# A short, growing lead for token-row gathers, and a pace for the second layer's returned gathers

## The chip, the cores and the metric

One Trainium2 chip, one NeuronCore. The metric is the device time of one execution in microseconds (us). TensorE, VectorE, ScalarE and GpSimd (PE, DVE, ACT and POOL in the profile) and the DMA queues that SyncE (SP) and GpSimd fill run side by side and are held together by semaphores alone, written out by hand.

## The reference

Tokens x (2 x 1024, width 256, f32) pass a mixture-of-experts layer, an attention layer and the same mixture-of-experts layer with the same weights again. What is computed:

```python
x = x + 0.5 * ffn(layernorm(x))          # layer 0 here
x = x + lightning_attention(layernorm(x))
x = x + 0.5 * ffn(layernorm(x))          # layer 1 here

# ffn: softmax over 32 experts, the 3 best of 8 groups, then the 6 best experts of a token
scores = softmax(x @ gate_weight.T)
group_mask = top3_of_8_groups(max over each group of 4)
topk_weight, topk_idx = top_k(where(mask, scores, 0), 6)
topk_weight = topk_weight / (topk_weight.sum() + 1e-20)
y = sum over chosen e of topk_weight * (silu(x @ w1[e].T) * (x @ w3[e].T)) @ w2[e].T
return y + (silu(x @ sw1.T) * (x @ sw3.T)) @ sw2.T       # shared expert
```

## The kernel before

There are 2,048 tokens (16 blocks of 128), six experts for each, so 12,288 token rows. They are sorted by expert; with each expert's share padded to whole tiles of 128 they fill at most ST = 128 tiles, which are worked on in NQ = 64 **pairs**. Unpadded they are NB = 96 gathers of 128 rows, that is NP = 48 pairs of gathers. `ffn(f)` runs the mixture layer, f = 0 first and f = 1 last; attention lies between.

One layer's loop over pairs, engine by engine:

- POOL gathers normalized token rows with indirect DMAs out of a table in HBM, two gathers for a pair, into one of eight row buffers (L436 to L444, the **token-row gathers**).
- PE transposes the rows of pair q+2 (L1028, which counts `e_xp`), multiplies pair q with its experts' up weights (`up`, L1038, which counts `e_h`), transposes the product of pair q-1 (L1053) and multiplies pair q-2 with the down weights (`down`, L1061, which counts `e_yp`). Only the first 48 pairs of the loop have something to transpose.
- DVE and ACT carry results between PSUM and SBUF; SP stores each two pairs of results in the slot table in HBM (L357) and counts `s_there`.

Then the results must come back to their tokens: for each of the six choices k and each block i of 128 tokens, an indirect DMA gathers 128 result rows out of the slot table (L473, the **returned gathers**). Layer 0 returns two choices here, 32 gathers, and the other four while attention runs. Layer 1 returns all six, 96 gathers numbered g = 0 to 95, choice 5 (the lowest tiles) first. ACT scales a pair of them into PSUM (L582) and DVE adds it to x (L889); choices 5 to 2 are waited for whole, 16 gathers at a time, and the last two choices by quarters of 4 gathers. The shared expert's matmuls (L946, L959) of layer 1 run after the loop, beside this. Eight stores of x end the kernel.

What sets the order: POOL works its queue strictly in the order written: all 96 token-row gathers of a layer, then the returned gathers. Waits in it before the change:

- A token-row gather of pair q waits until PE has transposed pair q minus AHEAD: the lead is 4 pairs in layer 0 and 8 in layer 1 (L437).
- Every fourth returned gather reads a register and waits until SP has stored the tiles that it reads (`stored`, L446).
- A returned gather waits until the buffer that it overwrites is free: in layer 1 g = 12 to 27 go into the row buffers and wait for transposes (L461), g = 28 on go into weights of the experts that are done (L463, `e_h` and `e_yp` of pair 48), g = 46 on for pair 56 (L466), g = 61 on for the end of the loop (L469).
- In layer 0 alone there is a **pace** (L471): returned gather g, g even, waits until `up` of 48 + g/2 pairs is done.

Of the kernel before, what the change touches and what calls it, by code (L numbers as in the profile page):

```python
# [16 lines left out]
NT = T // P  # L17
# [11 lines left out]
NQ = ST // 2  # L29
NB = T * TOPK // P  # L30
NP = NB // 2
# [6 lines left out]
EDGE = 8  # L38
EARLY_PAIRS, MAXIMA_AT = 14, 4
AHEAD = 4, 8  # L40
FILLS, FILL = 6, 8
EARLY = 2
GONE, DONE = 6, 7
REST = TOPK - EARLY
ADDS = REST + EARLY - 1
RY = 2
PACED = NQ - NT
RA = 2 * RY
KEEP = 28
RO = 4  # L50
# [34 lines left out]
def hold(eng, sem, value, held):  # L85

    eng.wait_ge(sem, value)
    eng.sem_inc(held, 1)  # L90
# [23 lines left out]
def program(nc, x_in, w13_in, w2_in, gate_in, sw13_in, sw2_in, wqkv_in, wg1_in, wg2_in, wo_in, nw_in,  # L114
            const_in, turn_in, out, table, y_table, columns_table):
    ctx = ExitStack()
    with ctx:
# [3 lines left out]
        def sem(name):  # L121
            return ctx.enter_context(nc.semaphore(name))
# [14 lines left out]
        def c(name, a=0, b=None):  # L137
# [8 lines left out]
        e_xp, e_in, e_xt, e_h, e_s, e_g, e_gp, e_gt, e_yp, e_y = (  # L146
            sem(f"e_{n}") for n in ("xp", "in", "xt", "h", "s", "g", "gp", "gt", "yp", "y"))
# [23 lines left out]
        def inverse_root(chp, out, value, ready):  # L171

            n = out.shape[1]
            chp(nc.gpsimd.tensor_tensor(out, value, eps_ln[:, 0:n], ALU.add))
            nc.gpsimd.tensor_tensor(out, out, half[:, 0:n], ALU.pow).then_inc(ready, 1)
# [37 lines left out]
        def moe(f, combine, share, ring, area, sw13, sw2):  # L213
# [7 lines left out]
            with ExitStack() as mem:  # L221
# [87 lines left out]
                done, read = f * NQ, f * NP  # L309

                def v3(ap, k):
                    return ap.rearrange("p (t k) -> p t k", k=k)
# [11 lines left out]
                with nc.Block() as block:  # L324
# [81 lines left out]
                    @block.gpsimd  # L406
                    def _(pool):
                        if f == 0:
                            nc.gpsimd.memset(half[:, :], -0.5).then_inc(s_half, 1)
                            chp(nc.gpsimd.memset(eps_ln[:, :], LN_EPS))  # L410

                        def sentinels():

                            if f == 0:
                                for k in range(NG - TOPG):
                                    value = -3.1e38 - 5e36 * k
                                    nc.gpsimd.memset(low[:, k:k + 1], value)
                                    last = nc.gpsimd.memset(v3(group, PADG)[:, :, NG + k:NG + k + 1], value)
                                    if k < PADE - E:
                                        last = nc.gpsimd.memset(v3(val, PADE)[:, :, E + k:E + k + 1], value)  # L420
                            else:
                                for padded, pad, n in ((group, PADG, NG), (val, PADE, E)):
                                    last = nc.gpsimd.tensor_copy(v3(padded, pad)[:, :, n:pad],
                                                                 low[:, 0:pad - n].unsqueeze(1).broadcast_to([P, NT, pad - n]))
                            nc.gpsimd.memset(ones[:, :], 1.0)
                            nc.gpsimd.memset(most[:, :], 0.0)
                            nc.gpsimd.memset(ones16[:, :], 1.0).then_inc(s_low, 1)

                        sentinels()
                        for k in range(NT // 2 if f == 0 else 0):  # L430
                            pool.wait_ge(s_var, 2 * k + 2)
                            inverse_root(chp, rs[:, 2 * k:2 * k + 2], v3(mv[:, :], 2)[:, 2 * k:2 * k + 2, 1], s_rstd)

                        pool.wait_ge(s_st, 80)
                        pool.wait_ge(s_slots, 1)
                        for q in range(NP):  # L436
                            if q >= AHEAD[f]:  # L437
                                pool.wait_ge(e_xp, read + q - AHEAD[f] + 1)
                            for a in range(2):
                                t = 2 * q + a  # L440
                                pool.indirect_dma_start(  # L441
                                    out=rows[q % RX][:, a * H:(a + 1) * H], out_offset=None, in_=table,
                                    in_offset=bass.IndirectOffsetOnAxis(ap=slots[:, t:t + 1], axis=0)
                                ).then_inc(s_rows[q % RX], 16)  # L444

                        def stored(k, q):  # L446

                            at = k * (NT // 4) + q
                            end = pool.value_load(last_of_column[at:at + 1, 0:1], min_val=1, max_val=ST)  # L449
                            hold(pool, s_there, end if f else end + 4, s_held)  # L450

                        pool.wait_ge(s_known, 2)
                        for n in range(columns):
                            k = TOPK - 1 - n
                            for i in range(NT):
                                g = n * NT + i
                                if i % 4 == 0:
                                    stored(k, i // 4)
                                if f == 0 and g == 0:
                                    pool.wait_ge(e_xp, NP)  # L460
                                if f == 1 and KEEP - NT <= g < KEEP and g % 2 == 0:  # L461
                                    pool.wait_ge(e_xp, read + NP - RX + (g - KEEP + NT) // 2 + 1)
                                if g == (KEEP if f else NT):  # L463
                                    pool.wait_ge(e_h, done + GONE * NT // 2)
                                    pool.wait_ge(e_yp, done + GONE * NT // 2)
                                if f == 1 and g == KEEP + len(spared):  # L466
                                    pool.wait_ge(e_h, done + NQ - EDGE)
                                    pool.wait_ge(e_yp, done + NQ - EDGE)
                                if f == 1 and g == ENDED:  # L469
                                    pool.wait_ge(e_yp, done + NQ)  # L470
                                if f == 0 and g % 2 == 0 and PACED + g // 2 <= NQ:  # L471
                                    pool.wait_ge(e_h, PACED + g // 2)
                                pool.indirect_dma_start(  # L473
                                    out=returned[g % len(returned)], out_offset=None, in_=y_table,
                                    in_offset=bass.IndirectOffsetOnAxis(
                                        ap=combine[:, i * TOPK + k:i * TOPK + k + 1], axis=0)
                                ).then_inc(s_back[n] if n < WHOLE else s_last[n - WHOLE][i // 4], 16)

                    @block.scalar
                    def _(act):  # L480
# [51 lines left out]
                        def columns_of(t, n):  # L532

                            _, values = nc.values_load_multi_w_load_instructions(
                                which[0:1, bass.ds(t + ST, n)], engines=[mybir.EngineType.Activation], min_val=0,
                                max_val=RR * P - 1, skip_runtime_bounds_check_because="within the ring")
                            return list(values)
# [378 lines left out]
                    def _(pe):  # L916
# [98 lines left out]
                        def experts_of(t, n):  # L1015

                            _, values = nc.values_load_multi_w_load_instructions(
                                which[0:1, bass.ds(t, n)], engines=[mybir.EngineType.PE], min_val=0, max_val=E - 1,
                                skip_runtime_bounds_check_because="at most the last expert")
                            return list(values)  # L1020
# [950 lines left out]
```

## Time and profile before

| | us |
|---|---|
| three runs | 809.05, 801.54, 800.12; median 801.54 |
| profiled execution | 807.87 |
| its span, first to last instruction | 806.1 |

| engine | busy us | share of the span |
|---|---|---|
| PE | 730.3 | 91% |
| DVE | 508.6 | 63% |
| POOL | 451.9 | 56% |
| ACT | 400.5 | 50% |

Layer 1's loop over pairs lasts from about 541 to 750 us of the span; what follows to 806.1 is called the tail here. A busy share is a mean over stages with different limits, so it says little; a timeline row gives the start, the duration, the engine, the line, what is written from what, how many instructions are merged, and in brackets how long the engine was idle before and what released it. "issue" means that it waited for nothing that the profile shows.

### The profile page before, as it was taken

To read this page: it belongs to the slowest core of one execution; us is meant where nothing else is said; L and a number is where in the kernel's file an instruction comes from. 1 tells how busy PE (TensorE), PEld (TensorE's weight loads), DVE (VectorE), ACT (ScalarE), POOL (GpSimd) and SP (SyncE) were. 2 spreads that over 40 slices of the span, in tenths; PEclk is the share of its full clock that TensorE was granted. 3 is DMA by queue.
4 is the path that set the end of the run, shared out by engine and by line. 5 is a ranking of instruction groups with operands and counts; after the bars stand their busy time and mean duration, and the time that the engine had idled before them with its cause. 6 is when DMAs were issued, how large, how long until landed. Compare 5 with 4: busy or idle time off the path is not lost. (4 is left out here: it accounts for less than half of the span.)

```text
span 806.1 us, 16209 instructions
## 1 busy us (share of the span) xinstructions
PE 730.3 (91%) x4554; PEld 589.9 (73%) x4555; DVE 508.6 (63%) x1391; ACT 400.5 (50%) x895; POOL 451.9 (56%) x479
## 2 busy tenths in 40 slices
PE   5888899999999998699999988279999999999896
PEld 5647788888888845577777777157888888888453
DVE  5685597444432257799999982965974444322686
ACT  2243344444455522366666643153544445555886
POOL 4002766555506645688887461027777554777774
PEclk9988899999999999899999995557999999999998
DMA  6792467654426664222222000904555444667735
GB/s 207 274 424 107 126 224 269 223 193 162 157 89 200 242 219 128 79 80 80 81 82 78 2 1 19 346 27 127 183 182 176 161 158 146 193 202 234 236 105 169
DMA packets 43654, 128.79 MB, mean 160 GB/s; under 512 B 8496, under 2 KB 16848, under 8 KB 40784
## 3 DMA queue, kind: packets, MB, share of 16 engines
q1 hardware_dynamic: 25168, 77.76, 25.8%
q0 software_dynamic: 18432, 50.36, 21.5%
q8 instruction: 29, 0.48, 0.3%
q14 instruction: 25, 0.20, 0.1%
HBM read 78.80 MB, written 49.28 MB: 159 GB/s over the span
## 5 line engine op out<-in xcount | busy, mean ns | idle before, releaser
L441 POOL DMA_INDIRECT held<-token_table,slots x192 | 185.4, 966 | 183.2 <-DVE slots L731 88.6
L1038 PE MATMUL bank<-w,xt 128*128 x1024 | 246.1, 384 | 0.0
L1038 PEld LDWEIGHTS bank<-w,xt 128*128 128x128 f32 x1024 | 189.5, 193 | 23.7 <-issue 0.3
L790 DVE TENSOR_TENSOR mids<-mids,bank 128x256 f32<-128x256 f32 x128 | 53.7, 419 | 169.8 <-ACT mids L522 169.8
L1061 PE MATMUL bank<-w,mids 128*128 x512 | 131.6, 380 | 0.0
L522 ACT ACTIVATE mids<-bank 128x256 f32<-128x256 f32 x128 | 49.2, 384 | 116.2 <-PE bank L1038 116.2
L545 ACT COPY xt<-ring 128x256 f32 x256 | 91.3, 407 | 23.8 <-DVE ring L780 23.7
L1061 PEld LDWEIGHTS bank<-w,mids 128*128 128x128 f32 x512 | 87.4, 190 | 7.1 <-issue 0.4
L780 DVE COPY ring<-bank 128x512 f32 (+1 forms) x96 | 66.3, 690 | 39.7 <-PE bank L1028 39.1
L473 POOL DMA_INDIRECT w<-slot_table,combine x72 | 68.1, 946 | 24.4 <-issue 22.0
L204 POOL DMA_INDIRECT ring<-slot_table,combine x64 | 65.2, 1020 | 27.1 <-issue 17.4
L1028 PE MATMUL bank<-const,held 128*128 128x128 f32 x384 | 60.5, 282 | 11.4 <-DMA held<-token_table,slots 8.6
L1028 PEld LDWEIGHTS bank<-const,held 128*128 128x128 f32 x384 | 49.4, 146 | 23.0 <-issue 8.4
L1251 POOL TENSOR_TENSOR root_a<-power_a,half 128x17 f32<-128x17 f32 (+2 forms) x20 | 51.6, 2579 | 18.3 <-DVE power_a L1694 12.6
L530 ACT COPY gT<-bank 128x512 f32<-128x512 f32 x64 | 37.5, 586 | 45.7 <-PE bank L1061 45.7
L530 ACT COPY ey<-bank 128x512 f32<-128x512 f32 x64 | 37.5, 586 | 43.2 <-PE bank L1061 43.2
L797 DVE COPY mids<-bank 128x256 f32<-128x256 f32 x128 | 53.4, 417 | 0.4 <-PE bank L1053 0.4
L1053 PE MATMUL bank<-const,mids 128*128 128x128 f32 x256 | 49.0, 273 | 0.0
L473 POOL DMA_INDIRECT held<-slot_table,combine x32 | 30.2, 945 | 29.8 <-PE bank L1038 22.2
L1053 PEld LDWEIGHTS bank<-const,mids 128*128 128x128 f32 x256 | 35.8, 141 | 13.2 <-DVE mids L790 0.5
L1712 DVE SCALAR_TENSOR_TENSOR ring<-bank,own_a 128x512 f32<-128x512 f32 x64 | 39.7, 682 | 0.8 <-PE bank L1364 0.6
L889 DVE TENSOR_TENSOR x<-x,bank 128x512 f32<-128x512 f32 x48 | 32.3, 686 | 9.2 <-ACT bank L582 6.1
(247 smaller groups left out, 1160.1 us busy)
## 6 DMA issues: line engine op xcount, KB each, us to landing
slot_table<-gT SPq DMA_DIRECT2D x32, 512.0 KB, 2.7
slot_table<-ey SPq DMA_DIRECT2D x32, 512.0 KB, 3.0
w<-in_w SPq DMA_DIRECT2D x12, 1024.0 KB, 17.1
slot_table<-w SPq DMA_DIRECT2D x6, 1024.0 KB, 5.6
held<-token_table,slots POOLq DMA_INDIRECT x192, 2.8
x<-in_x SPq DMA_DIRECT2D x4, 512.0 KB, 6.1
token_table<-held SPq DMA_DIRECT2D x4, 512.0 KB, 2.9
held<-in_turn SPq DMA_DIRECT2D x4, 512.0 KB, 3.5
```

Source lines behind the costliest of these rows:

```text
L204: nc.gpsimd.indirect_dma_start(out=back[j % RB][:, k * H:(k + 1) * H], out_offset=None, in_=y_table, in_offset=bass.IndirectOffsetOnAxis(a ...
L441: pool.indirect_dma_start(out=rows[q % RX][:, a * H:(a + 1) * H], out_offset=None, in_=table, in_offset=bass.IndirectOffsetOnAxis(ap=slots ...
L473: pool.indirect_dma_start(out=returned[g % len(returned)], out_offset=None, in_=y_table, in_offset=bass.IndirectOffsetOnAxis(ap=combine[:, ...
L530: nc.scalar.copy(y[u // 2][:, u % 2 * 2 * H:(u % 2 + 1) * 2 * H], bY[u % 2][:, :]).then_inc(e_y, 1)
L545: last = nc.scalar.copy(xt[u % 2][:, a * H:(a + 1) * H].rearrange("p (k i) -> p k i", k=KC), blocks[:, :, bass.ds(column[a], P)])
L780: last = nc.vector.tensor_copy(blocks[:, :, bass.ds(at, 2 * P)].rearrange("p k (a i) -> p k a i", a=2), new)
L790: nc.vector.tensor_tensor(two(eg[u % 2][:, :]), two(es[u % 2][:, :]), part(u, 1), ALU.mult).then_inc(e_g, 1)
L797: nc.vector.tensor_copy(egT[u % 2][:, :], bG[u % 2][:, 0:2 * P]).then_inc(e_gt, 1)
L1028: last = nc.tensor.transpose(bX[u % 2][:, a * H + k * P:a * H + (k + 1) * P], rows[u][:, a * H + k * P:a * H + (k + 1) * P], ident)
L1038: last = nc.tensor.matmul(bH[u % 2][:, a * 2 * I:(a + 1) * 2 * I], xt[u % 2][:, a * H + k * P:a * H + (k + 1) * P], w13[:, bass.ds(expert[ ...
L1053: last = nc.tensor.transpose(bG[u % 2][:, a * P:(a + 1) * P], eg[u % 2][:, a * I:(a + 1) * I], ident)
L1061: last = nc.tensor.matmul(bY[u % 2][:, a * H:(a + 1) * H], egT[u % 2][:, a * I:(a + 1) * I], w2[:, bass.ds(expert[a] * H, H)], start=True, ...
```

## The change

The lead of the token-row gathers is no longer constant: it is 3 pairs for q = 0 to 5 and grows by one for every six pairs, up to the old value (4 in layer 0 from q = 6 on; in layer 1: 4 from q = 6, 5 from 12, 6 from 18, 7 from 24, 8 from 30 on). And the pace now holds in layer 1 too, with its own start: returned gather g, g even and at most 48, waits until `up` of 40 + g/2 pairs of layer 1 is done.

```diff
@@ -38,13 +38,14 @@
 AHEAD = 4, 8
+NEAR, NEARER = 3, 6
...
-PACED = NQ - NT
+PACED = NQ - NT, NP - AHEAD[1]
@@ -434,8 +435,9 @@
                         for q in range(NP):
-                            if q >= AHEAD[f]:
-                                pool.wait_ge(e_xp, read + q - AHEAD[f] + 1)
+                            ahead = min(AHEAD[f], NEAR + q // NEARER)
+                            if q >= ahead:
+                                pool.wait_ge(e_xp, read + q - ahead + 1)
@@ -468,8 +470,8 @@
-                                if f == 0 and g % 2 == 0 and PACED + g // 2 <= NQ:
-                                    pool.wait_ge(e_h, PACED + g // 2)
+                                if g % 2 == 0 and PACED[f] + g // 2 <= NQ:
+                                    pool.wait_ge(e_h, done + PACED[f] + g // 2)
```

No instruction moves past another; POOL's queue only has other waits. The first place is the start of layer 1's token-row gathers on POOL, from q = 0. Before:

```order
L441 DMA held<-token_table,slots 128x256 [waits s_slots_1,s_st_1]
L441 DMA held<-token_table,slots 128x256 x15
L441 DMA held<-token_table,slots 128x256 [waits e_xp]
L441 DMA held<-token_table,slots 128x256
L441 DMA held<-token_table,slots 128x256 [waits e_xp]
```

And with the change:

```order
L443 DMA held<-token_table,slots 128x256 [waits s_slots_1,s_st_1]
L443 DMA held<-token_table,slots 128x256 x5
L443 DMA held<-token_table,slots 128x256 [waits e_xp]
L443 DMA held<-token_table,slots 128x256
L443 DMA held<-token_table,slots 128x256 [waits e_xp]
```

Six gathers (three pairs) are issued without a wait instead of sixteen; from q = 3 on each pair waits for `e_xp`.

The second place is POOL's returned gathers of layer 1 from g = 44 to 62, where the last paced ones stand (`lastcol` is the register read of `stored`, `w` and `ring` are the buffers written). Before:

```order
L473 DMA w<-slot_table,combine 128x256 [waits s_there_1]
L473 DMA w<-slot_table,combine 128x256
L473 DMA w<-slot_table,combine 128x256 [waits e_yp,e_h]
L473 DMA w<-slot_table,combine 128x256
L449 TENSOR_LOAD lastcol
L449 ISA x2
L473 DMA w<-slot_table,combine 128x256 [waits s_there_1]
L473 DMA ring<-slot_table,combine 128x256 x3
```

And with the change:

```order
L475 DMA w<-slot_table,combine 128x256 [waits s_there_1,e_h]
L475 DMA w<-slot_table,combine 128x256
L475 DMA w<-slot_table,combine 128x256 [waits e_h,e_yp]
L475 DMA w<-slot_table,combine 128x256
L451 TENSOR_LOAD lastcol
L451 ISA x2
L475 DMA w<-slot_table,combine 128x256 [waits s_there_1,e_h]
L475 DMA ring<-slot_table,combine 128x256 x3
```

Every even gather up to g = 48 (the seventh row here) has `e_h` among its waits; the 47 gathers behind it keep the waits that they had.

## Rows read from the trace of the kernel before

**Rows 1.** The chain that ended last, in order of time: start us, us, what

```profile
748.69 3.01 DMA slot_table<-ey
...
752.06 0.95 POOL ring L473
...
795.84 4.28 DMA w<-slot_table,combine
800.13 0.48 ACT bank L582
...
801.83 0.69 DVE x L889
```

**Rows 2.** Timeline of POOL, returned gathers of layer 1: g = 4, 12, 48

```profile
682.07 0.94 POOL L473 DMA_INDIRECT more<-slot_table,combine  x1 [6.09 <-SPq L365]
...
692.04 0.94 POOL L473 DMA_INDIRECT held<-slot_table,combine  x1 [0.30 <-issue]
...
737.04 0.95 POOL L473 DMA_INDIRECT w<-slot_table,combine  x1 [0.30 <-issue]
```

**Rows 3.** Timeline of PE, layer 1: `up` of pairs 46 and 63, and what follows

```profile
697.16 1.89 PE L1038 MATMUL bank<-w,xt 128*128 x8
...
745.07 1.89 PE L1038 MATMUL bank<-w,xt 128*128 x8
746.79 0.38 PE L1053 MATMUL bank<-const,mids 128*128 128x128 f32 x2
```

**Rows 4.** Timeline of POOL, layer 0: the last paced gather, g = 30

```profile
281.51 0.94 POOL L473 DMA_INDIRECT w<-slot_table,combine  x1 [0.61 <-PE bank L1038]
```

**Rows 5.** Timeline of PE, layer 0: what follows `up` of pair 62

```profile
281.07 0.38 PE L1053 MATMUL bank<-const,mids 128*128 128x128 f32 x2
```

**Rows 6.** Timeline of ACT in the tail

```profile
782.14 1.66 ACT L582 ACTIVATE bank<-w,share 128x256 f32<-128x256 f32 x4
...
795.99 1.67 ACT L582 ACTIVATE bank<-w,share 128x256 f32<-128x256 f32 x4 [0.37 <-DVE x L889]
800.13 1.67 ACT L582 ACTIVATE bank<-w,share 128x256 f32<-128x256 f32 x4 [2.48 <-DMA w<-slot_table,combine]
```

**Rows 7.** Returned gathers: the group in the stretch 753 to 806 us

```profile
L473 POOL DMA_INDIRECT w<-slot_table,combine x35 | 33.1, 946 | 10.7 <-issue 10.7
```

**Rows 8.** The source line L473: how long its gathers take to land

```profile
DMA to landing us min/median/max: 2.7/2.8/6.6
```

**Rows 9.** Timeline of POOL, layer 1's token-row gathers: q = 3, one beside DVE, q = 29

```profile
545.08 0.94 POOL L441 DMA_INDIRECT held<-token_table,slots  x1 [0.30 <-issue]
...
585.04 1.35 POOL L441 DMA_INDIRECT held<-token_table,slots  x1 [0.30 <-issue]
...
612.32 0.95 POOL L441 DMA_INDIRECT held<-token_table,slots  x1 [0.30 <-issue]
```

**Rows 10.** Timeline of PE, layer 1: transposes of pairs 0, 21 and 22

```profile
541.63 1.09 PE L1028 MATMUL bank<-const,held 128*128 128x128 f32 x4 [3.91 <-DMA held<-token_table,slots]
...
609.41 0.60 PE L1028 MATMUL bank<-const,held 128*128 128x128 f32 x4
...
612.66 0.60 PE L1028 MATMUL bank<-const,held 128*128 128x128 f32 x4
```

**Rows 11.** Timeline of POOL, layer 0: token-row gather q = 5; the first returned gather

```profile
87.61 0.95 POOL L441 DMA_INDIRECT held<-token_table,slots  x1 [0.30 <-issue]
...
239.87 0.95 POOL L473 DMA_INDIRECT held<-slot_table,combine  x1 [18.70 <-PE bank L1038]
```

**Rows 12.** Timeline of PE, layer 0: transpose of pair 2; two following `up`

```profile
84.05 1.09 PE L1028 MATMUL bank<-const,held 128*128 128x128 f32 x4 [1.39 <-issue]
...
234.36 1.89 PE L1038 MATMUL bank<-w,xt 128*128 x8
...
237.17 1.89 PE L1038 MATMUL bank<-w,xt 128*128 x8
```

**Rows 13.** Timeline of DVE, layer 1, beside the gather at 585.04

```profile
584.88 0.69 DVE L819 TENSOR_TENSOR more<-more 128x512 f32<-128x512 f32 x1
```

## The prediction

> **What bounds the kernel now.** I read first the chain that ended last, in order of time, then the timeline of each engine in it. PE carries layer 1's loop without a gap to about 750 us; then comes the last store of results, which lands at 748.69 + 3.01 = 751.7, and from 752.06 on every step of the chain is a gather on POOL, to the last at 795.84. It lands 4.28 us later, ACT starts on it at 800.13, DVE adds, and the last stores of x end the span at 806.1 [rows 1]. So the tail ends when POOL has issued its 96th returned gather, plus 10.3 us (806.1 - 795.84).
>
> POOL's own rate is what the reader is to see next. From g = 12 at 692.04 on [rows 2] nothing holds it: each gather shows 0.30 us of "issue" idle and 0.946 us of work. Up to g = 95 that is 83 steps in 103.80 us, 1.2506 us each, also beyond the end of the loop, where the group of 35 has the same mean [rows 7]. Two gathers take 2.50 us. A pair of the loop, once there is nothing left to transpose, takes PE 2.818 us: `up` of pair 46 starts at 697.16 and of pair 63 at 745.07, 17 steps in 47.91 us [rows 3]. POOL is the faster of the two, so in the kernel before it runs ahead of PE by the end of the loop: g = 48 is issued at 737.04 [rows 2], while PE still works on pair 60.
>
> ACT and DVE are close behind POOL in the tail. ACT has done all it could at 795.99 + 1.67 = 797.66 and then waits 2.48 us for the last gathers [rows 6]. Free of POOL the tail could end 2.5 us earlier, no more.
>
> **The pace of the returned gathers.** This is the term that counts. Gather g (even, up to 48) now waits until `up` of 40 + g/2 pairs is done; g = 48 waits for all 64. PE ends pair 63's `up` when it goes on to the transpose at 746.79 [rows 3]. From such an end to the gather it releases I take layer 0, which is paced already: PE goes on at 281.07 [rows 5], the gather that waited for it starts at 281.51 [rows 4], 0.44 us. So g = 48 starts no earlier than 746.79 + 0.44 = 747.23, against 737.04: 10.19 us late. The delay builds up on the way: g = 4, which a store holds until 682.07 now [rows 2], will wait for `up` of pair 41. Back from pair 46's start at 697.16 [rows 3] lie one step of 2.81 us and four of 3.25, those that still hold transposes (612.66 - 609.41, [rows 10]); so pair 41's starts at 681.35 and ends 1.7 later, and g = 4 comes at about 683.5. From there on the gathers have PE's rate and no longer their own.
>
> Behind g = 48 stand 47 gathers in POOL's queue. All their other waits are met: SP's last store has landed at 751.7 [rows 1], when only g = 52 is due, and g = 60, the first that followed it before, comes at 762.2; the loop's end frees the last buffers at about 750, before g = 61 at 763.5. So they go back to back: 747.23 + 47 x 1.2506 = 806.01 for g = 95, against 795.84: **+10.17 us**. Those who wait are ACT and DVE. Choice 1's first quarter ends with g = 67, at 747.23 + 19 x 1.2506 = 770.99, and has landed 2.8 us later [rows 8], 773.8, before ACT takes it at 782.14 [rows 6]: no wait. Its last quarter (g = 79 at 786.0, landed at 788.8) comes just when ACT gets to it. The quarters of choice 0 come late: g = 83, 87, 91 land at 793.8, 798.8 and 803.8, where ACT was through with all three quarters at 797.66 before. What it does between (1.67 us a quarter) fits into the 5.0 us between quarters, so the end follows POOL alone: 806.01 + 4.28 = 810.29 for ACT's last start, and the same 6.0 us behind it.
>
> The Trainium skill (DMA: Bandwidth & Descriptors, "Anatomy of one DMA — SWDGE (gpsimd) path") fits such a transfer at about 2.0 us plus bytes over 436 GB/s, by estimate 2.3 us for these 128 KB. The trace disagrees for the last one, with 4.28. By the page's figure in the new kernel alone the sum would be 8.2 instead of 10.2.
>
> **The lead.** It adds waits that I cost at nothing, because every one is met when POOL comes to it. In layer 1 q = 3 now waits for the transposes of pair 0, which end at 541.63 + 1.09 = 542.72, and is issued at 545.08 anyway, since the six gathers ahead of it take POOL that long [rows 9, 10]. The lead grows by one pair in six as POOL gains on PE, 2.50 against 3.25 us a pair, so the slack shrinks but holds: only near q = 29 does it run out. That pair waits for the transposes of pair 22 (612.66 + 0.60 = 613.3) and is issued now at 612.32 [rows 9, 10], so it loses 0.9 us, while PE needs it only seven pairs, over 20 us, later. In layer 0 the one new distance is for q = 3 to 5: q = 5 needs the transposes of pair 2, done at 84.05 + 1.09 = 85.14 [rows 12], and is issued at 87.61 [rows 11]. The cover is POOL's own queue; were it gone, a late gather would cost PE its excess over two pairs of slack, about 6.5 us. Upper bound for this part: 0.9 us, lower bound 0; I take 0.
>
> **Sum.** 807.87 + 10.2 = 818.0 for an execution like the profiled one. That one lies 6.3 us above the median of the runs, 801.54, of which one is at 809.05 too. On the median: 801.54 + 10.2 = **811.7 us**.
>
> **Rivals.**
>
> 1. *Gathers are faster than the profile shows.* The tail of the kernel before would then be ACT's and DVE's, ready at 797.66 instead of 800.13. With a gather each p us the new end is ready at 747.23 + 47p + 4.28. p = 1.2 gives 807.9, still +10.2; p = 1.15 gives +7.9; p = 1.0 gives +0.9. For it: the runs' median is 6.3 us below the profiled execution. Against it: the tail can explain at most 2.5 of these, and a run without profile took 809.05. Time: 802 to 809.5.
>
> 2. *Faster than before.* The mechanism would be relief of PE: back-to-back gathers would slow the weight and activation reads in pairs 46 to 63, and the pace, which spreads them, would give that back. The loop would have to end earlier by the whole delay, since g = 48 hangs on its end, so it decides from 10.2 / 17 = 0.6 us a pair. Against it: in layer 0 before 239.87 no gather is in flight [rows 11], and two following `up` are 237.17 - 234.36 = 2.81 us apart [rows 12]; with the densest gathers they are 2.818 [rows 3]. There are 0.1 us to get back. Time: 801.4, or with such a relief below 793.
>
> 3. *More than the sum.* The gathers of g = 48 to 60 move from the loop, where DVE is idle, into the tail. Where DVE worked from SBUF to SBUF, at 584.88 [rows 13], a gather took 1.35 instead of 0.95 us [rows 9]. If the tail's DVE work did this, 47 gathers would cost up to 0.4 x 47 = 19 us more. Against it: the 35 gathers that lie there already have a mean of 946 ns [rows 7]. Some are stretched at most, or a pause like a register read after a wait costs one gather's time: 813 to 820.
> The Trainium skill states the lock behind this (SBUF — State Buffer, "SBUF: two separate sides"): a DVE operation that holds the port pair shared with GpSimd keeps it from writing descriptors, and so speaks against a change that puts gathers beside DVE work. The row at 585.04 agrees, the tail's group does not show it.
>
> 4. *The pace does nothing*, as the lead does: that needs `up` of 64 pairs to be done before POOL reaches g = 48, and PE is 10 us too late for that. I give it no chance of its own beside rival 2.
>
> **How the numbers follow.** Forecast 0.70, rival 1 0.17, rival 2 0.04, rival 3 0.09. The forecast's own range is 809.5 to 814 from the landing of the last gather (2.8 or 4.28 us) and the spread of the runs' fastest two about their middle; a median that falls on an execution like that at 809.05 would lie near 818. The whole range leaves out rival 2, the fastest of rival 1 and the worst of rival 3: 804 to 817.5. One per cent, 8 us, is about what a measurement of this kernel can tell from no change; slower by more than it begins at 809.6. The forecast is nearly wholly there, rival 3 wholly, rival 1 seldom: slower 0.78, within 1% 0.18, faster 0.04.
>
> **What would show it.** In the changed kernel's trace: the first returned gather of layer 1 near 677 instead of 671.3, and g = 48 at about 747.2, released by PE's L1038 as are most even ones before it; then 47 steps of 1.25 us; the last gather near 806.0, the span's end near 816.3; ACT's L582 idle in front of each quarter of choice 0 for more than 2 us, released by a DMA. The token-row gathers of layer 1 begin back to back and show no idle over 0.3 us before about q = 28; PE's loop starts and ends as before, to 0.3 us. The forecast is wrong if g = 48 is issued at 747 and the end does not follow (rival 1), if the loop ends earlier (rival 2), or if gathers behind 750 take more than 1.3 us a step (rival 3).

## The result and the profile after

| | median us | runs | profiled execution | its span |
|---|---|---|---|---|
| before, the three runs shown ahead of the prediction | 801.54 | 3 | 807.87 | 806.1 |
| before, all runs | 807.85 | 10 (798.92 to 809.42) | | |
| changed | 818.83 | 10 (813.32 to 820.59) | 820.66 | 818.9 |

The changed kernel is slower: 1.0156 times the time before, 95% interval 1.0114 to 1.0198, that is 12.6 us (9.2 to 16.0) on 807.85; the two medians are 11.0 us apart. The forecast was slower by 10.2 us. The figure of 811.7 and the range of 804 to 817.5 were wrong all the same: they stood on a median of three runs that lay 6 us below what the kernel before takes in ten. Executions fall into a faster and a slower state, every figure here is of the faster one, and two executions of the kernel before beside the experiments, 1228 and 1231 us at granted clocks of 0.65 and 0.56, are left out as slow.

The chain that ended last, in order of time, of the changed kernel (start us, us, what). It answers to [rows 1]:

```profile
744.86 1.74 PE bank L1040 x8
746.66 0.72 issue
747.39 0.94 POOL w L475
...
749.88 0.95 POOL w L475
...
808.63 3.44 DMA w<-slot_table,combine
812.10 0.48 ACT bank L584
...
813.80 0.69 DVE x L891
```

The store of the last results is gone from the chain. It goes now from PE's `up` of pair 62 (L1040) straight to POOL's g = 46 and stays on POOL to the last gather: the pace, not the data, decides when the last 50 gathers (g = 46 to 95) begin.

POOL's timeline, changed kernel, g = 0, 4, 12, 17, 46, 48 and 95 (answers to [rows 2]):

```profile
679.43 0.94 POOL L475 DMA_INDIRECT more<-slot_table,combine  x1 [6.04 <-PE bank L1040]
...
685.93 0.94 POOL L475 DMA_INDIRECT more<-slot_table,combine  x1 [1.05 <-PE bank L1040]
...
699.44 0.94 POOL L475 DMA_INDIRECT held<-slot_table,combine  x1 [1.56 <-PE bank L1040]
...
707.55 0.94 POOL L475 DMA_INDIRECT held<-slot_table,combine  x1 [1.55 <-PE bank L1040]
...
747.39 0.94 POOL L475 DMA_INDIRECT w<-slot_table,combine  x1 [1.15 <-PE bank L1040]
...
749.88 0.95 POOL L475 DMA_INDIRECT w<-slot_table,combine  x1 [0.30 <-issue]
...
808.63 0.94 POOL L475 DMA_INDIRECT w<-slot_table,combine  x1 [0.30 <-issue]
```

And PE's timeline there: what follows the `up` of pairs 62 and 63, and the shared expert's first matmuls (answers to [rows 3]):

```profile
746.42 0.38 PE L1055 MATMUL bank<-const,mids 128*128 128x128 f32 x2
...
749.23 0.38 PE L1055 MATMUL bank<-const,mids 128*128 128x128 f32 x2
...
752.57 7.03 PE L948 MATMUL bank<-ring,sw 128*128 128x512 f32 x16
```

These two traces lie 2.4 us apart for a reason that is not the pace. The shared expert begins at 752.57, where the kernel before had this:

```profile
750.13 7.03 PE L946 MATMUL bank<-ring,sw 128*128 128x512 f32 x16
```

So every comparison of traces below counts from this matmul, "the loop's end". From there to the last gather the kernel before takes 795.84 - 750.13 = 45.71 us, the changed one 808.63 - 752.57 = 56.06, which is 10.35 more; to the end of the span 55.97 and 66.33, 10.36 more. The 12.8 us between the spans are these 10.4 and the 2.4 ahead of them.

**Where the 2.4 us come from.** POOL's first token-row gather of layer 0 starts at 74.75 us before and at 76.71 after, 1.96 us later; no instruction ahead of it differs. The other 0.5 us arise between there and the loop of layer 1. That loop itself is equally long in both: from its first transpose (541.63 before, 544.05 after) to the loop's end it takes 208.50 and 208.52 us. From POOL's first gather to the loop's end the kernel before takes 675.4 us and the changed one 675.9, and the ten traces of this document lie between 674.2 and 676.5. PE's timeline ahead of POOL's first gather, kernel before:

```profile
46.01 7.13 PE L946 MATMUL bank<-ring,sw 128*128 128x512 f32 x16 [1.70 <-DVE gT L666]
...
70.06 1.91 PE L959 MATMUL bank<-sw,gT 128*128 128x256 f32 x8
```

and of the changed kernel:

```profile
45.99 8.83 PE L948 MATMUL bank<-ring,sw 128*128 128x512 f32 x16 [3.12 <-DVE gT L668]
...
70.44 3.48 PE L961 MATMUL bank<-sw,gT 128*128 128x256 f32 x8
```

The same 16 matmuls took 7.13 and 8.83 us, the same 8 took 1.91 and 3.48. PE had been idle 1.70 and 3.12 us before the 16. The windows of the two kernels show the granted clock (the third number from the right; before it the busy times of PE, its loads, DVE, ACT and POOL; behind it the DMA share and GB/s). Before:

```profile
45.00:50.00 5.00, 3.99 (x10) 1.84 (x11) 4.76 (x25) 0.00 (x0) 0.00 (x0) 1.00 1.00 418
...
70.00:75.00 5.00, 5.00 (x29) 4.22 (x28) 2.46 (x12) 0.28 (x1) 0.25 (x1) 1.00 0.00 0
```

Changed:

```profile
45.00:50.00 5.00, 4.01 (x6) 1.69 (x7) 4.76 (x25) 0.00 (x0) 0.00 (x0) 0.66 1.01 421
...
70.00:75.00 5.00, 5.00 (x23) 4.17 (x22) 1.58 (x10) 0.67 (x1) 0.00 (x0) 0.66 0.00 0
```

A mean of 0.66 is a stretch partly at 1.2 and partly at 2.4 GHz, where the other trace has 2.4 throughout. This differs from one execution to the next of one and the same kernel. Of the kernel before, the runs timed beside the first experiments go from 802.84 us at a mean granted clock of 0.945 to 810.84 at 0.932; the changed kernel's go from 813.32 at 0.938 to 820.59 at 0.924.

**What ACT makes of it.** ACT's timeline, changed kernel, the four quarters of the last choice (answers to [rows 6]):

```profile
796.33 1.67 ACT L584 ACTIVATE bank<-w,share 128x256 f32<-128x256 f32 x4 [1.96 <-DMA w<-slot_table,combine]
802.30 1.67 ACT L584 ACTIVATE bank<-w,share 128x256 f32<-128x256 f32 x4 [4.30 <-DMA w<-slot_table,combine]
807.18 1.67 ACT L584 ACTIVATE bank<-w,share 128x256 f32<-128x256 f32 x4 [3.20 <-DMA w<-slot_table,combine]
812.10 1.67 ACT L584 ACTIVATE bank<-w,share 128x256 f32<-128x256 f32 x4 [3.26 <-DMA w<-slot_table,combine]
```

ACT waits for gathers four times and for 12.7 us in all, where it waited once, for 2.48 us. PE idles more in the tail, behind DVE's adds (2.89 and 3.23 us ahead of its last two groups of matmuls, once 1.05 before); its granted clock from 750 us to the end is 0.84 instead of 0.93. No cost of that shows: the span ends 10.27 us after the last gather, against 10.26.

**The lead.** The one place where it was to bind, q = 29 of layer 1, on POOL's timeline of the changed kernel (answers to [rows 9]):

```profile
612.71 0.94 POOL L443 DMA_INDIRECT held<-token_table,slots  x1 [0.77 <-PE bank L1030]
613.96 0.94 POOL L443 DMA_INDIRECT held<-token_table,slots  x1 [0.30 <-issue]
615.96 0.94 POOL L443 DMA_INDIRECT held<-token_table,slots  x1 [1.06 <-PE bank L1030]
```

Waits of 0.5 and 0.8 us beyond the usual 0.30 stand at q = 28 and 29, and none in the 56 gathers before; PE shows no gap there.

### The profile page after: what moved, and what is told of

Same layout as the page of the kernel before. It is cut to its first block and busy times, and to the rows that moved or that the text cites. A ratio compares the mean times of both kernels' runs of the same rounds, so it can differ in the third digit from the quotient of the medians.

```text
span 818.9 us, 16217 instructions
## 1 busy us (share of the span) xinstructions
PE 734.4 (90%) x4554; PEld 592.6 (72%) x4555; DVE 509.4 (62%) x1391; ACT 400.6 (49%) x895; POOL 451.5 (55%) x479
## 5 line engine op out<-in xcount | busy, mean ns | idle before, releaser
L1040 PE MATMUL bank<-w,xt 128*128 x1024 | 246.4, 384 | 0.0
L1040 PEld LDWEIGHTS bank<-w,xt 128*128 128x128 f32 x1024 | 189.6, 193 | 23.7 <-issue 0.5
L475 POOL DMA_INDIRECT w<-slot_table,combine x72 | 68.1, 945 | 27.7 <-issue 20.2
L891 DVE TENSOR_TENSOR x<-x,bank 128x512 f32<-128x512 f32 x48 | 32.6, 687 | 18.7 <-ACT bank L584 11.7
```

The lines of the kernel that those rows point to most:

```text
L475: pool.indirect_dma_start(out=returned[g % len(returned)], out_offset=None, in_=y_table, in_offset=bass.IndirectOffsetOnAxis(ap=combine[:, ...
L1040: last = nc.tensor.matmul(bH[u % 2][:, a * 2 * I:(a + 1) * 2 * I], xt[u % 2][:, a * H + k * P:a * H + (k + 1) * P], w13[:, bass.ds(expert[ ...
```

## The experiments

The ratio is always to runs of the kernel before on the same chip: 17 for e1, e2, e3 and e6, median 806.97, and 27 for e4, e5, e7 and e8, median 807.87.

**Is it the pace or the lead?** e1 undoes the pace of layer 1:

```diff
-                                if g % 2 == 0 and PACED[f] + g // 2 <= NQ:
+                                if f == 0 and g % 2 == 0 and PACED[f] + g // 2 <= NQ:
```

> The change with its pace of layer 1 undone: only the short, growing lead stays. Theory (the pace is the whole loss, the lead's waits are all met): same as the kernel before, within 1 us on a median and with g = 48 of the returned gathers about 61.9 us before the end of the tail's last but 47th gather step, that is the last 84 gathers back to back at 1.25 us. Rival (part of the 11 us comes from the lead, for instance from PE starting layer 1's loop later): slower than before by 2 us or more.

Measured: 0.9992 (0.9957 to 1.0026), median 807.86. From the loop's end to the last gather 45.76 us, against 45.71. The timed runs allow an effect of the lead between 3.5 us faster and 2.1 slower, the trace shows none.

e2 undoes the lead and keeps the pace:

```diff
-                            ahead = min(AHEAD[f], NEAR + q // NEARER)
+                            ahead = AHEAD[f]
```

> The change with the old constant lead (4 and 8 pairs): only the pace of layer 1's returned gathers stays. Theory: the whole loss, +10 to +11 us on the kernel before, and in its trace 0.65 to 0.9 us from the end of the up of pair 63 to gather g = 48, then 47 steps of 1.25 us. Rival (the lead takes or gives part): off from the changed kernel by 2 us or more.

Measured: 1.0118 (1.0084 to 1.0153), 9.5 us on 806.97, median 818.27. From the loop's end to the last gather 56.10 us, against 56.06 with both parts. The pace is the whole loss.

**Does a delay of POOL's queue reach the end, wherever it arises?** e3 ends the pace early, e6 starts it four pairs later:

```diff
-                                if g % 2 == 0 and PACED[f] + g // 2 <= NQ:
+                                if g % 2 == 0 and PACED[f] + g // 2 <= NQ and (f == 0 or g <= 24):
```

> The change, but in layer 1 the pace ends with g = 24, which waits for the up of pair 51. That up ended at 713.0 us in the kernel before, so g = 24 comes at 713.4 instead of 707.05, 6.3 us late, and 71 gathers follow back to back. Theory (a delay of POOL's queue reaches the end one to one, as long as it is over what ACT and DVE hide): +6 us. Rival (what counts is that gathers are late at the loop's end, where the shared expert begins; an early delay is made good): +2 us or less.

Measured: 1.0093 (1.0058 to 1.0128), 7.5 us, median 815.38; in the trace 6.8 us (52.51 against 45.71). The rival falls. The half microsecond over the 6.3 is there when g = 24 starts. POOL's timeline, at g = 16, 17, 18 and 24:

```profile
702.93 0.94 POOL L475 DMA_INDIRECT held<-slot_table,combine  x1 [0.61 <-issue]
705.42 0.95 POOL L475 DMA_INDIRECT held<-slot_table,combine  x1 [1.55 <-PE bank L1040]
706.67 0.95 POOL L475 DMA_INDIRECT held<-slot_table,combine  x1 [0.30 <-issue]
...
714.17 0.94 POOL L475 DMA_INDIRECT held<-slot_table,combine  x1 [0.30 <-issue]
```

and PE's, where it goes on after `up` of pair 51, which g = 24 waits for:

```profile
713.23 0.38 PE L1055 MATMUL bank<-const,mids 128*128 128x128 f32 x2
```

g = 24 comes 0.94 us after its release, where the expectation had 0.4. Two things would each give this, and e3 does not tell them apart. g = 24 has two waits on PE (`e_h` and `e_xp`), and gathers with two start 0.94 us after their release in the changed kernel too. And g = 17, which has no wait of its own in the program, still has POOL pause 1.55 us ahead of it, so that the queue alone could not have brought g = 24 before 714.17 either. In e2 and e6 POOL stood idle ahead of g = 24 for 0.33 and 0.36 us, just over its usual 0.30, and g = 24 again came 0.94 us after its release; that speaks for the two waits.

```diff
-PACED = NQ - NT, NP - AHEAD[1]
+PACED = NQ - NT, 44
```

> The change with the pace of layer 1 from 44 instead of 40: g waits for the up of 44 + g/2 pairs, so g = 40 waits for the last one and 55 gathers stand behind it instead of 47. Theory: eight more gathers move behind the loop, 8 x 1.25 = 10 us more than the changed kernel, +20 to +21 us on the kernel before. Rival (gathers take less than 1.25 us when no profile is taken, and the timed runs show it): 8 x 1.0 = 8 us more or less.

Measured: 1.0257 (1.0221 to 1.0293), 20.7 us (17.8 to 23.6), median 829.42; in the trace 65.88 - 45.71 = 20.2 us. Eight more gathers behind the loop are 9.8 us more than in the changed kernel, 1.23 us each.

**What does a gather cost in the tail, in timed runs?** e4 adds 16 to the kernel before, into buffers that nobody reads:

```diff
+                                if f == 1 and ENDED < g <= ENDED + EXTRA:
+                                    pool.indirect_dma_start(
+                                        out=extra[g - ENDED - 1], out_offset=None, in_=y_table,
+                                        in_offset=bass.IndirectOffsetOnAxis(
+                                            ap=combine[:, i * TOPK + k:i * TOPK + k + 1], axis=0)
+                                    ).then_inc(s_extra, 16)
```

> The kernel before with 16 more gathers of 128 rows into unused buffers, read by nobody, issued on POOL behind g = 61 of layer 1's returned gathers (each ahead of one of the next 16). It measures what one gather in the tail costs when no profile is taken. Theory (POOL issues one per 1.25 us with or without a profile, and all of it reaches the end): 16 x 1.25 = 20 us more than the kernel before. Rival (the profile lengthens a gather, and without one it takes about 1.0 us): 16 us or less, and less again by what ACT and DVE hide.

Measured: 1.025 (1.0207 to 1.0293), 20.2 us (16.7 to 23.7), median 827.71: 1.26 us a gather (1.05 to 1.48). In the trace 65.69 - 45.71 = 19.98 us. The ratio speaks for 1.25 us; its interval reaches down to 1.05 and so alone does not exclude rival 1 wholly. Together with e6's trace and ratio it leaves that rival no support.

**Is it the lateness or the waits as such?** e5 keeps all the pace's waits, and more, but eight pairs earlier:

```diff
-PACED = NQ - NT, NP - AHEAD[1]
+PACED = NQ - NT, 32
```

> The change with the pace of layer 1 from 32 instead of 40: the pace's waits are all in the program, one on every even gather up to g = 64, but each asks for a pair eight earlier, and g = 48 for the up of 56 pairs, done 14 us before POOL comes to it. Theory (the loss is lateness, not the waits as such): same as the kernel before within 1 us. Rival (each wait has a price of its own in POOL's queue, such as 0.3 us, 33 of them): +5 us or more.

Measured: 0.9997 (0.9967 to 1.0027), median 808.20; from the loop's end to the last gather 45.80 us. A wait that is met costs nothing here.

In this trace, though, the chain that ended last does not run through POOL in the tail. Of its steps:

```profile
757.41 10.18 PE bank L948 x16
...
794.13 1.97 PE bank L961 x8
796.17 1.98 PE bank L961 x8
798.17 0.70 DVE x L771
```

and ACT's last step waited for its gathers only 0.78 us:

```profile
797.24 1.67 ACT L584 ACTIVATE bank<-w,share 128x256 f32<-128x256 f32 x4 [0.78 <-DMA w<-slot_table,combine]
```

The 16 matmuls of the first row, the shared expert's second group, took 10.18 us, where in most other traces, the kernel before among them, they took 8.8: PE's granted clock around them is 0.70 here (757 to 768 us) and 0.81 in the kernel before (760 to 769). So the other engines were later against the loop's end, and POOL's end and theirs nearly met.

**How far is POOL ahead of ACT and DVE as the tail's bound?** e7 leaves the last choice's gathers out and lets ACT scale the rows of the one before again, so that its result lacks one expert's rows:

```diff
-                        for n in range(columns):
+                        for n in range(columns - (f == 1)):
...
-                                        act.wait_ge(s_last[n - WHOLE][p // 2], NT // 4 * 16)
+                                        act.wait_ge(s_last[0][p // 2], NT // 4 * 16)
...
-                            bR[p % 2][:, i % 2 * H:(i % 2 + 1) * H], returned[n * NT + i], ACT.Copy,
+                            bR[p % 2][:, i % 2 * H:(i % 2 + 1) * H], returned[min(n, TOPK - 2) * NT + i], ACT.Copy,
```

> The kernel before without the 16 returned gathers of layer 1's last choice; ACT scales the rows of the choice before it again in their place (this leaves out one expert's rows, all else is done). POOL is done 20 us earlier, so the tail is ACT's and DVE's alone. Theory (POOL leads them by only 2.5 us in the kernel before): 2 to 3 us less than before. Rival (POOL is all of the tail's bound): up to 20 us less.

Measured: 0.998 (0.9951 to 1.001), 1.6 us less with an interval that holds zero; the trace says it more exactly, 803.8 - 749.78 = 54.02 us from the loop's end to the end of the span, against 55.97, 1.95 us less. POOL is done 20 us earlier and only 1.95 of them show. ACT's last step is released by DVE now, and the chain that ended last runs through PE's shared expert, ACT and DVE (first ACT's timeline, then rows of the chain):

```profile
797.69 1.67 ACT L582 ACTIVATE bank<-w,share 128x256 f32<-128x256 f32 x4 [0.37 <-DVE x L889]
```

```profile
759.62 8.82 PE bank L946 x16
...
797.02 1.98 PE bank L959 x8
799.03 0.70 DVE x L769
```

So the bound behind POOL is not ACT and DVE alone: PE's shared expert is part of it, and its granted clock moves it. The 1.95 us hold for traces with 8.8 us in the first row; with e5's 10.18 they would shrink to about 0.6, an estimate from the difference of the two rows.

**Can POOL's queue be had earlier?** e8 is the kernel before with the first returned choice's quarters in another order:

```diff
-                            for i in range(NT):
+                            turn = [2, 0, 1, 3] if f == 1 and n == 0 else range(4)
+                            for i in [4 * q + j for q in turn for j in range(4)]:
```

> The kernel before with the four quarters of layer 1's first returned choice gathered in the order 2, 0, 1, 3 instead of 0, 1, 2, 3. With this input quarter 2 needs stored tiles only up to the 59th, quarter 0 up to the 68th, quarter 1 up to the 73rd and quarter 3 up to the 75th, so POOL has work where it stood 6.09 us for a store. Theory (POOL's queue is what ends the tail, up to ACT and DVE, 2.5 us behind it): POOL's last gather about 5 us earlier, the span 2.5 us shorter than before. Rival (the stall only moves to another quarter): same as before.

Measured: 0.9982 (0.9955 to 1.0009), median 806.88. POOL's timeline, the 5th gather in the new order (no longer waiting), the 9th and the 29th:

```profile
677.93 0.94 POOL L474 DMA_INDIRECT more<-slot_table,combine  x1 [0.30 <-issue]
...
684.10 0.94 POOL L474 DMA_INDIRECT more<-slot_table,combine  x1 [1.47 <-SPq L365]
...
711.00 0.95 POOL L474 DMA_INDIRECT w<-slot_table,combine  x1 [2.19 <-PE bank L1062]
```

and what POOL waited for ahead of the returned gathers, from the rows of that source line:

```profile
  PE bank L1062: 2.2, 1
  SPq L365: 2.1, 3
```

The stall for a store shrank from 6.1 us to 1.5, but 2.2 us of it came back at g = 28, at L1062, the `down` that frees the first weights to be overwritten. The last gather comes 43.14 us after the loop's end instead of 45.71, 2.6 us earlier rather than 5. That is enough to hand the tail to PE's shared expert, ACT and DVE: the span ends 54.02 us after the loop's end, as in e7. So e8 gains 1.95 us in the trace, and in timed runs 1.5 us with an interval that holds zero. It beats the changed kernel plainly; against the kernel before no gain can be claimed.

The traces in one table (us; the loop's end is the start of the shared expert's first matmul):

| kernel | loop's end | last gather | gather after loop's end | span's end after the last gather |
|---|---|---|---|---|
| before | 750.13 | 795.84 | 45.71 | 10.26 |
| changed | 752.57 | 808.63 | 56.06 | 10.27 |
| e1 lead only | 749.91 | 795.67 | 45.76 | 10.23 |
| e2 pace only | 750.50 | 806.60 | 56.10 | 10.20 |
| e3 pace to g = 24 | 750.42 | 802.93 | 52.51 | 10.27 |
| e4 16 gathers more | 748.26 | 813.95 | 65.69 | 10.35 |
| e5 pace from 32 | 747.57 | 793.37 | 45.80 | 10.23 |
| e6 pace from 44 | 751.54 | 817.42 | 65.88 | 10.18 |
| e7 no last choice | 749.78 | 775.55 | 25.77 | 28.25 |
| e8 third quarter first | 751.78 | 794.92 | 43.14 | 10.88 |

In the first eight rows the last column is the same to 0.2 us, whatever the gather's time; in the last two it is not, since there POOL isn't what ends the tail. The e5 row agrees by chance, since its chain that ended last is not POOL's either.

## Why the prediction was right and where it was wrong

**The level was wrong.** The step that failed is "801.54 + 10.2 = 811.7": the difference was put on the median of three runs. I had seen that the profiled execution lay 6.3 us above it and one of the three runs at 809.05, and treated 807.87 as the odd one. With the other 7 of ten runs the median is 807.85, and the sum on it is 818.05; measured 818.83. What I lacked was the spread of the kernel itself, some 12 us from 798.92 to 810.84 over all its runs, in which three runs can fall anywhere; that two of the three were among the fastest was chance. The range's upper end, 817.5, held less of this than was known from the four times at hand. "A median that falls on an execution like that at 809.05 would lie near 818" was the case that came, and it stood outside my own range.

**The pace: right.** Sum +10.17 us; in the traces +10.35 to the last gather and +10.36 to the end, +9.5 in e2's ratio, +11.0 between the medians, +12.6 in the changed kernel's ratio with 10.2 inside its interval. Three terms of it moved:

- From `up` of pair 63 to g = 48 I took 0.44 us; it is 749.88 - 749.23 = 0.65. g = 48 wasn't held by its own wait. g = 46, with two waits on PE (`e_h` and `e_yp`), came 747.39 - 746.42 = 0.97 us after its release instead of 0.44, and g = 47 and 48 followed at POOL's own 1.25 us.
- 47 steps of 1.25 us: 808.63 - 749.88 = 58.75, forecast 58.78.
- The last gather landed in 3.44 us, not 4.28, and the end came 6.8 us after ACT's start, not 6.0. The two cancel, and the table shows their sum to be the steady one; why is not shown. The landing that the prediction drew from the Trainium skill (DMA: Bandwidth & Descriptors, "Anatomy of one DMA — SWDGE (gpsimd) path"), an estimate of 2.3 us, is not seen: the shortest landing of a returned gather in these traces is 2.6 us. The choice between it and the row's 4.28 was beside the point, since a shorter landing did not bring a shorter tail.

Of the signs named for it, the 47 steps, the release by L1040 and g = 4 (685.93 - 2.44 = 683.5) came. Two did not: PE's loop was to end as before to 0.3 us and ended 2.4 us later, though its length was the same, and ACT was to wait over 2 us ahead of each of the four quarters, while ahead of the first it waited 1.96.

**The lead: right, at nothing.** e1 shows it (0.9992). The waits came at q = 28 and 29, where they were forecast, 1.2 us together instead of 0.9.

**The cover by ACT and DVE** was put at 2.5 us. It is 1.95 (e7, e8): I had let ACT start at 797.66, when it still would have waited for DVE's adds, as it does in e7's row. And I had left PE's shared expert out of what runs beside POOL; e5's trace shows that at a lower granted clock it takes up most of the rest.

**The rivals.** Rival 1 rested on an opposition of the profiled execution to the timed runs. Timed runs of the kernel before reach the profiled execution's time and more, and their times go with the granted clock; where in the program a run of 800 us gains its time isn't shown, since no such run was traced. e4 priced a gather in timed runs at 1.26 us, and e6's 20.7 us are about what 1.25 us gives (10.2 + 8 x 1.25 = 20.2), where 1.0 us would give 747.23 + 55 + 4.28 - 797.66 = 8.9 by the rival's own sum. Rival 2 falls: the 17 steps of PE from pair 46 to 63 take 47.92 us with the pace (699.58 to 747.50), 47.91 without. Rival 3 falls as forecast: gathers beside the tail's DVE work keep 0.94 to 0.95 us. The Trainium skill (SBUF — State Buffer, "SBUF: two separate sides") has the lock for DVE operations in a two-port mode or with two SBUF inputs. The 48 adds of the tail (L891) read only one input from SBUF, x, and the other from PSUM, so they are no test of it. The rival's second half, a pause of one gather's length, did come, at g = 17, and was made good before g = 48, because PE's rate held POOL back anyway. Its cause stays open, and no run was made for it. It comes at the same gather wherever the pace holds POOL back: in the changed kernel, e2, e3 and e6, and at g = 17 of layer 0 in the kernel before (264.86, again 1.55 us of idle). It is absent from layer 1 where POOL is not held back, in e5 too, whose waits are all met. In the four paced traces g = 17 starts 0.56 to 0.62 us after the end of the `up` that g = 18 waits for, though it doesn't wait for it in the program.

## What to carry to other kernels

A queue that works without a gap up to the end of the program has no slack: pacing it by an engine that is slower (2.82 us a pair of tiles against 2.50) moves its whole backlog behind that engine's end. The queue then ends later by as much as the last paced entry is late, 10 us here, and each further entry left behind it costs one step of the queue more (1.23 us in e6). Ask of each wait that is added whether it is met when the queue comes to it; met waits were free here, all 33 of them in e5. Before making the queue shorter, look what ends next: here the other engines were within 2 us of it. And put a forecast difference on a base whose spread is known: count traces from a common event close ahead of the change, and do not take three runs for the level.

## What the runs showed of the hardware beyond that

- The same routing stage took 73.3 to 76.7 us to POOL's first gather in ten traces, in which no instruction ahead of that gather differs but for line numbers, with PE's granted clock at one of its two levels for other stretches each time. PE pauses there for 1 to 3 us several times, and whether the matmuls behind a pause run at 1.2 or 2.4 GHz differs between executions: the same 16 (L946 before, at about 46 us) took 7.13 us in seven traces and 8.74, 8.83 and 10.16 in the other three. Behind layer 1's loop the shared expert's second 16 took 8.8 us in eight traces and 10.2 in two (e4, e5).
- A gather with one wait on PE starts 0.44 us after PE goes on, one with two such waits 0.94 to 0.97 us (g = 12, 14, 16 and 46 of the changed kernel), even if one of the two has long been met (g = 12, 14 and 16, whose transposes were done).
